# Eight squares of a feed forward on ScalarE alone, with new orders of the steps

## The diff under test

All eight squares become steps of ACT, so the POOL branch goes, and the loop lists of POOL lose `sq.1`, `sq.3`, `sq.5` and `sq.7`. No operation changes its shape or its type. Beside that the lists of all engines are ordered anew. The core of the diff (the lists of the loop around the second feed forward, and the branch):

```diff
 PE_STEPS = steps("""
...
-    scores.7 pv.4 wo.1 pv.5 l0_out.0 l0_out.1 wo.2 l0_out.2 pv.6 l0_out.3 pv.7 f0_out.0 low.0 wo.3 f0_out.1 fc.0
-    fc.1 f0_out.2 fc.2 low.1 f0_out.3 fc.3 fc.4 fc.5 fc.6 fc.7 proj.0 proj.1 proj.2 proj.3 G.0 G.1 V.0 V.1
+    pv.4 scores.7 wo.1 pv.5 l0_out.0 l0_out.1 wo.2 pv.6 l0_out.2 l0_out.3 pv.7 f0_out.0 low.0 wo.3 f0_out.1 fc.0
+    fc.1 fc.2 fc.3 f0_out.2 low.1 f0_out.3 fc.4 fc.5 fc.6 fc.7 proj.0 proj.1 proj.2 proj.3 G.0 G.1 V.0 V.1
 """)
 ACT_STEPS = steps("""
...
-    f0_hi.0 a_yrs.2 l0_out.2 l0_yrs.2 l0_out.3 f0_hi.1 l0_yrs.3 pv.6 pv.7 f0_hi.2 low.0 f1_hi.2 wo.3 f0_out.0
-    a_yrs.3 f0_out.1 f0_yrs.0 f0_hi.3 fc.0 f1_hi.3 sq.0 f0_yrs.1 sq_hi.0 fc.1 f0_out.2 fc.2 f0_yrs.2 low.1 sq.2
-    f0_out.3 sq_hi.1 f0_yrs.3 fc.3 sq_hi.2 fc.4 a_hi.0 sq_hi.3 fc.5 sq.4 sq_hi.4 fc.6 sq_hi.5 fc.7 sq.6 sq_hi.6
-    sq_hi.7 a_hi.1 a_hi.2 a_hi.3 f1_norm_y.0 G.0 f1_norm_y.1 G.1 V.0 f1_norm_y.2 V.1 f1_norm_y.3
+    f0_hi.0 f1_hi.1 l0_out.2 l0_yrs.2 f0_hi.1 pv.6 l0_out.3 l0_yrs.3 pv.7 f1_hi.2 f0_out.0 low.0 f0_hi.2 wo.3
+    f0_yrs.0 f0_hi.3 f0_out.1 a_yrs.3 f0_yrs.1 fc.0 sq.0 fc.1 f1_hi.3 fc.2 sq_hi.0 sq.2 sq.1 f0_out.2 sq_hi.1
+    f0_yrs.2 low.1 fc.3 f0_out.3 a_hi.0 sq.3 sq_hi.2 fc.4 sq_hi.3 sq.4 fc.5 fc.6 f0_yrs.3 sq.5 sq_hi.4 sq.6
+    sq_hi.5 fc.7 sq_hi.6 sq.7 sq_hi.7 a_hi.1 a_hi.2 a_hi.3 f1_norm_y.0 f1_norm_y.1 G.0 f1_norm_y.2 G.1 V.0 V.1
+    f1_norm_y.3
 """)
...
 POOL_STEPS = steps("""
-    keep.0 l0_stat.0 l0_stat.1 l0_stat.2 l0_stat.3 den.0 f1_stat.0 f1_stat.1 f0_stat.0 f0_stat.1 f0_stat.2
-    f1_stat.2 f0_stat.3 f1_stat.3 sq.1 a_stat.0 a_stat.1 sq.3 sq.5 a_stat.2 sq.7 a_stat.3 f1_ystat.0 f1_add.0
-    f1_ystat.1 f1_ystat.2 f1_add.1 f1_add.2 f1_ystat.3 f1_add.3
+    keep.0 l0_stat.0 l0_stat.1 l0_stat.2 l0_stat.3 den.0 f1_stat.0 f1_stat.1 f0_stat.0 f0_stat.1 f1_stat.2
+    f0_stat.2 f0_stat.3 f1_stat.3 a_stat.0 a_stat.1 a_stat.2 a_stat.3 f1_ystat.0 f1_ystat.1 f1_add.0 f1_add.1
+    f1_ystat.2 f1_add.2 f1_ystat.3 f1_add.3
 """)
...
-                if step == "sq":
-
-                    wait_read(pool, b, S_free, NS, S_USE[("fc", j)])
-                    pool.tensor_tensor(rl(j), rl(j), rl(j), ALU.mult) \
-                        .then_inc(sq_ready[j % 2], 1)
```

More of the change, by code:

```diff
@@ L36 @@
 PE_FIRST = steps("""
-    ssm_T.0 lin.0 l0_proj.0 l0_proj.1 qk.0 u_T.0 v_T.0 big_T.0 u_fast.0 l0_out.0 l0_out.1 big_B.0 l0_out.2
-    fc_T.0 l0_out.3 fc_T.1 pr_T.0 f0_out.0 pr_T.1 pr_scales.0 f0_out.1 u_sum.0 f0_out.2 f0_out.3 h_T.0 h_B.0 G.0
-    G.1 V.0 V.1
+    ssm_T.0 lin.0 qk.0 l0_proj.0 l0_proj.1 u_T.0 v_T.0 big_T.0 u_fast.0 l0_out.0 big_B.0 l0_out.1 fc_T.0
+    l0_out.2 fc_T.1 l0_out.3 f0_out.0 pr_T.0 pr_T.1 f0_out.1 pr_scales.0 f0_out.2 u_sum.0 f0_out.3 h_T.0 h_B.0
+    G.0 G.1 V.0 V.1
@@ L40 @@
 """)
 PE_STEPS = steps("""
-    scores.0 scores.1 scores.2 scores.3 pv.0 scores.4 pv.1 l0_proj.0 scores.5 l0_proj.1 wo.0 pv.2 scores.6 pv.3
-    scores.7 pv.4 wo.1 pv.5 l0_out.0 l0_out.1 wo.2 l0_out.2 pv.6 l0_out.3 pv.7 f0_out.0 low.0 wo.3 f0_out.1 fc.0
-    fc.1 f0_out.2 fc.2 low.1 f0_out.3 fc.3 fc.4 fc.5 fc.6 fc.7 proj.0 proj.1 proj.2 proj.3 G.0 G.1 V.0 V.1
+    scores.0 scores.1 scores.2 scores.3 pv.0 scores.4 pv.1 l0_proj.0 scores.5 l0_proj.1 pv.2 wo.0 scores.6 pv.3
+    pv.4 scores.7 wo.1 pv.5 l0_out.0 l0_out.1 wo.2 pv.6 l0_out.2 l0_out.3 pv.7 f0_out.0 low.0 wo.3 f0_out.1 fc.0
@@ L45 @@
+    fc.1 fc.2 fc.3 f0_out.2 low.1 f0_out.3 fc.4 fc.5 fc.6 fc.7 proj.0 proj.1 proj.2 proj.3 G.0 G.1 V.0 V.1
 """)
 PE_LAST = steps("""
-    scores.0 scores.1 scores.2 scores.3 pv.0 scores.4 pv.1 scores.5 wo.0 scores.6 pv.2 scores.7 pv.3 pv.4 wo.1
-    pv.5 wo.2 pv.6 pv.7 low.0 wo.3 fc.0 fc.1 fc.2 low.1 fc.3 fc.4 fc.5 fc.6 fc.7 proj.0 proj.1 proj.2 proj.3
+    scores.0 scores.1 scores.2 scores.3 pv.0 scores.4 pv.1 scores.5 pv.2 scores.6 wo.0 scores.7 pv.3 pv.4 wo.1
+    pv.5 wo.2 pv.6 pv.7 low.0 wo.3 fc.0 fc.1 fc.2 fc.3 low.1 fc.4 fc.5 fc.6 fc.7 proj.0 proj.1 proj.2 proj.3
@@ L49 @@
 """)
 ACT_FIRST = steps("""
[L51 to L55, removed]
+    ssm_T.0 l0_hi.0 l0_hi.1 softplus_A.0 l0_hi.2 lin.0 w_hi.0 l0_hi.3 pr_sums.0 l0_proj.0 l0_proj.1 abs.0 qk.0
@@ L56 @@
+    exp.0 ln.0 fc_sums.0 dA.0 ct.0 wo_scale.0 u_T.0 v_T.0 l0_out.0 l0_yrs.0 u_fast.0 l0_out.1 l0_yrs.1 l0_out.2
+    f0_hi.0 w_hi.1 l0_yrs.2 fc_T.0 l0_out.3 f0_hi.1 l0_yrs.3 w_hi.2 fc_T.1 f0_hi.2 f0_out.0 f0_yrs.0 f0_hi.3
+    pr_T.0 pr_T.1 f0_out.1 pr_scales.0 f0_yrs.1 a_hi.0 w_hi.3 f0_out.2 w_hi.4 f0_yrs.2 f0_out.3 u_sum.0 f0_yrs.3
+    a_hi.1 a_hi.2 a_hi.3 G.0 G.1 V.0 V.1
 """)
 ACT_STEPS = steps("""
-    scores.0 p_hi.0 scores.1 l0_hi.0 l0_hi.1 p_hi.1 l0_hi.2 scores.2 p_hi.2 pv.0 l0_hi.3 scores.3 pv.1 p_hi.3
@@ L59 @@
-    l0_proj.0 scores.4 p_hi.4 l0_proj.1 abs.0 exp.0 ln.0 wo.0 a_yrs.0 dA.0 pv.2 ct.0 scores.5 p_hi.5 scores.6
-    pv.3 p_hi.6 pv.4 f1_hi.0 wo.1 a_yrs.1 scores.7 p_hi.7 pv.5 l0_out.0 l0_yrs.0 l0_out.1 l0_yrs.1 f1_hi.1 wo.2
-    f0_hi.0 a_yrs.2 l0_out.2 l0_yrs.2 l0_out.3 f0_hi.1 l0_yrs.3 pv.6 pv.7 f0_hi.2 low.0 f1_hi.2 wo.3 f0_out.0
-    a_yrs.3 f0_out.1 f0_yrs.0 f0_hi.3 fc.0 f1_hi.3 sq.0 f0_yrs.1 sq_hi.0 fc.1 f0_out.2 fc.2 f0_yrs.2 low.1 sq.2
-    f0_out.3 sq_hi.1 f0_yrs.3 fc.3 sq_hi.2 fc.4 a_hi.0 sq_hi.3 fc.5 sq.4 sq_hi.4 fc.6 sq_hi.5 fc.7 sq.6 sq_hi.6
@@ L64 @@
-    sq_hi.7 a_hi.1 a_hi.2 a_hi.3 f1_norm_y.0 G.0 f1_norm_y.1 G.1 V.0 f1_norm_y.2 V.1 f1_norm_y.3
+    scores.0 p_hi.0 l0_hi.0 scores.1 p_hi.1 l0_hi.1 scores.2 l0_hi.2 pv.0 l0_hi.3 p_hi.2 scores.3 l0_proj.0
+    p_hi.3 pv.1 scores.4 l0_proj.1 abs.0 exp.0 ln.0 p_hi.4 wo.0 pv.2 a_yrs.0 ct.0 scores.5 scores.6 p_hi.5 dA.0
+    pv.3 pv.4 p_hi.6 scores.7 wo.1 a_yrs.1 f1_hi.0 pv.5 p_hi.7 l0_out.0 l0_out.1 l0_yrs.0 wo.2 l0_yrs.1 a_yrs.2
+    f0_hi.0 f1_hi.1 l0_out.2 l0_yrs.2 f0_hi.1 pv.6 l0_out.3 l0_yrs.3 pv.7 f1_hi.2 f0_out.0 low.0 f0_hi.2 wo.3
@@ L65 @@
+    f0_yrs.0 f0_hi.3 f0_out.1 a_yrs.3 f0_yrs.1 fc.0 sq.0 fc.1 f1_hi.3 fc.2 sq_hi.0 sq.2 sq.1 f0_out.2 sq_hi.1
+    f0_yrs.2 low.1 fc.3 f0_out.3 a_hi.0 sq.3 sq_hi.2 fc.4 sq_hi.3 sq.4 fc.5 fc.6 f0_yrs.3 sq.5 sq_hi.4 sq.6
+    sq_hi.5 fc.7 sq_hi.6 sq.7 sq_hi.7 a_hi.1 a_hi.2 a_hi.3 f1_norm_y.0 f1_norm_y.1 G.0 f1_norm_y.2 G.1 V.0 V.1
+    f1_norm_y.3
 """)
 ACT_LAST = steps("""
-    scores.0 p_hi.0 scores.1 p_hi.1 scores.2 p_hi.2 scores.3 pv.0 scores.4 pv.1 p_hi.3 p_hi.4 wo.0 scores.5
-    a_yrs.0 pv.2 p_hi.5 f1_hi.0 scores.6 p_hi.6 pv.3 scores.7 pv.4 wo.1 a_yrs.1 pv.5 p_hi.7 f1_hi.1 wo.2 a_yrs.2
@@ L69 @@
-    pv.6 f1_hi.2 pv.7 low.0 wo.3 a_yrs.3 f1_hi.3 fc.0 fc.1 sq.0 sq_hi.0 fc.2 low.1 sq_hi.1 sq.2 fc.3 sq_hi.2
-    fc.4 sq_hi.3 fc.5 sq.4 sq_hi.4 fc.6 sq_hi.5 fc.7 sq.6 sq_hi.6 sq_hi.7 f1_norm_y.0 f1_norm_y.1 f1_norm_y.2
-    f1_norm_y.3
+    scores.0 p_hi.0 scores.1 scores.2 p_hi.1 pv.0 p_hi.2 scores.3 p_hi.3 scores.4 pv.1 p_hi.4 scores.5 pv.2
+    p_hi.5 wo.0 scores.6 a_yrs.0 p_hi.6 pv.3 scores.7 pv.4 f1_hi.0 wo.1 a_yrs.1 pv.5 p_hi.7 f1_hi.1 wo.2 a_yrs.2
+    pv.6 f1_hi.2 pv.7 low.0 wo.3 a_yrs.3 fc.0 f1_hi.3 fc.1 sq.0 fc.2 sq_hi.0 sq.1 low.1 sq.2 sq_hi.1 fc.3
@@ L72 @@
+    sq_hi.2 sq.3 fc.4 sq_hi.3 fc.5 sq.4 fc.6 sq_hi.4 sq.5 sq.6 fc.7 sq_hi.5 sq.7 sq_hi.6 sq_hi.7 f1_norm_y.0
+    f1_norm_y.1 f1_norm_y.2 f1_norm_y.3
 """)
 DVE_FIRST = steps("""
-    l0_stat.0 l0_stat.1 ssm_norm.0 l0_stat.2 take.0 l0_lo.0 l0_lo.1 l0_stat.3 v_norm.0 l0_lo.2 w_lo.0 l0_lo.3
-    b_center.0 pr_scale.0 o_center.0 lin_center.0 A_coef.0 delta.0 cum.0 biggest.0 fc_scale.0 num.0 rden.0
-    u_gate.0 z.0 wo_center.0 s.0 w.0 big_diag.0 xs.0 fc_sign.0 l0_res.0 f0_stat.0 scales.0 l0_res.1 f0_lo.0
@@ L77 @@
-    pr_sign.0 f0_stat.1 l0_res.2 f0_stat.2 w_lo.1 l0_res.3 f0_lo.1 f0_stat.3 f0_lo.2 u_parts.0 f0_lo.3 f0_res.0
-    a_stat.0 w_lo.2 f0_res.1 w_lo.3 a_stat.1 f0_res.2 a_lo.0 v_parts.0 a_stat.2 f0_res.3 h_bound.0 a_stat.3
-    h_one.0 a_lo.1 a_lo.2 a_lo.3 w_lo.4 h_scale.0 G.0 G.1 V.0 V.1
+    l0_stat.0 ssm_norm.0 l0_stat.1 take.0 l0_lo.0 l0_stat.2 l0_stat.3 l0_lo.1 l0_lo.2 A_coef.0 l0_lo.3 v_norm.0
+    w_lo.0 b_center.0 pr_scale.0 o_center.0 lin_center.0 pr_sign.0 delta.0 cum.0 fc_scale.0 num.0 u_gate.0
@@ L80 @@
+    biggest.0 rden.0 z.0 wo_center.0 s.0 w.0 xs.0 big_diag.0 fc_sign.0 scales.0 l0_res.0 f0_stat.0 l0_res.1
+    f0_stat.1 f0_lo.0 l0_res.2 f0_stat.2 w_lo.1 l0_res.3 f0_lo.1 w_lo.2 f0_stat.3 f0_lo.2 f0_res.0 f0_lo.3
+    a_stat.0 u_parts.0 f0_res.1 a_stat.1 a_lo.0 f0_res.2 a_stat.2 f0_res.3 a_stat.3 a_lo.1 a_lo.2 w_lo.3 a_lo.3
+    h_bound.0 v_parts.0 h_one.0 w_lo.4 h_scale.0 G.0 G.1 V.0 V.1
 """)
 DVE_STEPS = steps("""
-    l0_stat.0 scores.0 scores.1 l0_stat.1 p_lo.0 l0_stat.2 rinv.0 rinv.1 scores.2 p_lo.1 l0_lo.0 l0_lo.1
@@ L83 @@
[L83 to L87, removed]
@@ L88 @@
-    f0_res.3 sq_lo.2 a_stat.2 sq_lo.3 a_stat.3 sq_lo.4 a_lo.0 sq_lo.5 proj.0 sq_lo.6 sq_lo.7 a_lo.1 a_lo.2
-    proj.1 a_lo.3 proj.2 f1_ystat.0 proj.3 f1_ystat.1 f1_ystat.2 G.0 f1_ystat.3 G.1 V.0 V.1
+    scores.0 l0_stat.0 scores.1 l0_stat.1 p_lo.0 l0_stat.2 scores.2 rinv.0 p_lo.1 l0_lo.0 l0_lo.1 l0_stat.3
```

(31 more changed lines are left out.)

## The computation

```python
x = x + _layernorm(_L0_attn_ref(_layernorm(x), ...))   # a state space scan, "l0"
x = x + _layernorm(_L0_ffn_ref(_layernorm(x), ...))    # a linear layer, "f0"
x = x + _layernorm(_L1_attn_ref(_layernorm(x), ...))   # attention, "a"
x = x + _layernorm(_L1_ffn_ref(_layernorm(x), ...))    # the second feed forward, "f1"
...
        h = _bitlinear(x, w_fc) + gate * (x @ v.T @ fast_b.T @ u.T)
        r = jnp.maximum(h, 0.0)
        return _bitlinear(r * r, w_proj)
```

## Where the time went without the edit

| what | value |
|---|---|
| median of 3 runs | 536.98 us (535.37 to 538.64) |
| the profiled execution, its own time | 536.78 us |
| its span in the trace | 534.9 us |
| PE busy | 458.3 us (86%) |
| DVE busy | 430.6 us (81%) |
| ACT busy | 369.3 us (69%) |
| POOL busy | 177.4 us (33%) |
| chain that ended last, by engine | PE 42%, DVE 27%, ACT 11%, issue 8%, DMA 8%, POOL 2% |

### One profiled run, no edit

How to read it: one execution, slowest core, us unless ns; L and a number is a source line. 1 busy time by engine, 2 the same in 40 slices (tenths; PEclk the granted TensorE clock), 3 DMA queues, 4 the chain that set the end, 5 groups by cost and what they waited for, 6 DMA issues and landing times.

```text
span 534.9 us, 9080 instructions
## 1 busy us (share of the span) xinstructions
PE 458.3 (86%) x2940; PEld 302.5 (57%) x2940; DVE 430.6 (81%) x1014; ACT 369.3 (69%) x805; POOL 177.4 (33%) x284
## 2 busy tenths in 40 slices
PE   2429846899899999899899998998999999988892
PEld 1115632556675586466775674666855865675372
DVE  7698982797998976989999967989999767666562
ACT  5634952479679955877789935896799556664962
POOL 3562240110043646301335644110435450001346
PEclk9965686999989999999899999999999999999998
DMA  7600425096374042484442152853740416474102
GB/s 266 176 1 0 61 45 133 0 153 126 59 138 80 1 93 106 111 164 82 94 83 55 20 137 78 161 113 59 137 78 0 78 39 138 79 122 77 20 1 78
DMA packets 139637, 46.05 MB, mean 86 GB/s; under 512 B 135677, under 2 KB 135870, under 8 KB 139358
## 3 DMA queue, kind: packets, MB, share of 16 engines
q1 hardware_dynamic: 139614, 45.77, 40.7%
HBM read 8.00 MB, written 4.19 MB: 23 GB/s over the span
## 4 chain that ended last, share of the span: by engine, by line
PE 42%; DVE 27%; ACT 11%; issue 8%; DMA 8%; POOL 2%; SPq 0%; POOLq 0%; DVEq 0%; ACTq 0%
PE ps_S L636 18%; PE ps_T L636 11%; PE ps_T L757 4%; DVE nmax L1442 4%; PE ps_F L636 4%; DMA xT_f<-xn_f 3%; DVE xn_f L1311 3%; DVE pre L1372 2%; DMA xT_b<-xn_b 2%; PE ps_T L761 2%; PE ps_F L698 2%; DVE st_l L1282 2%; ACT pr L1019 2%; ACT r L1029 2%; DVE xn_b L1319 1%
## 5 line engine op out<-in xcount | busy, mean ns | idle before, releaser
L636 PE MATMUL ps_S<-xT_a,gT 128*128 128x512 f16 x384 | 86.9, 379 | 5.9 <-ACT pr L979 5.9
L636 PE MATMUL ps_S<-xT_b,t_fc 128*128 128x512 f16 x256 | 65.8, 378 | 2.5 <-DVE tT L1438 2.1
L636 PEld LDWEIGHTS ps_S<-xT_a,gT 128*128 128x128 f16 x384 | 36.8, 98 | 49.1 <-ACT pr L979 8.2
L757 PE MATMUL ps_T<-vv,pT 128*128 128x256 f16 x512 | 61.2, 273 | 2.0 <-DVE on L1453 1.0
L636 PE MATMUL ps_T<-t_pr,r 128*128 128x256 f16 x512 | 57.1, 273 | 2.1 <-DVE r L1469 2.1
L757 PEld LDWEIGHTS ps_T<-vv,pT 128*128 128x128 f16 x512 | 49.5, 98 | 13.5 <-DVE on L1453 1.9
L636 PEld LDWEIGHTS ps_T<-t_pr,r 128*128 128x128 f16 x512 | 49.8, 98 | 9.6 <-DVE r L1469 2.9
L1526 POOL TENSOR_TENSOR ve_f<-power_f,ln_eps 128x2 f32<-128x2 f32 x32 | 9.2, 287 | 134.8 <-DVE xn_b L1319 89.6
L979 ACT ACTIVATE pr<-ps_S,nmax,c_qk 128x1024 f32<-128x1024 f32 x32 | 38.4, 1199 | 17.4 <-DVE nmax L1445 16.8
L1427 DVE TENSOR_TENSOR p_part<-pr,p_part 128x1024 f16<-128x1024 f32 x32 | 38.8, 1212 | 5.6 <-ACT p_part L986 5.6
L636 PEld LDWEIGHTS ps_S<-xT_b,t_fc 128*128 128x128 f16 x256 | 24.2, 97 | 32.6 <-issue 2.8
(11 more groups left out here) (253 smaller groups left out, 1041.8 us busy)
## 6 DMA issues: line engine op xcount, KB each, us to landing
xin<-in_x SPq DMA_DIRECT2D x8, 512.0 KB, 4.1
out<-xb SPq DMA_DIRECT2D x16, 256.0 KB, 2.2
r<-in_pr_w SPq DMA_DIRECT2D x1, 1024.0 KB, 7.9
r<-in_fc SPq DMA_DIRECT2D x1, 1024.0 KB, 9.9
pT<-p_part SPq DMA_TRANSPOSE x64, 3.2
xT_f<-xn_f SPq DMA_TRANSPOSE x32, 3.3
xb<-in_vo SPq DMA_DIRECT2D x1, 512.0 KB, 3.8
xb<-in_qk SPq DMA_DIRECT2D x1, 512.0 KB, 5.1
```

What stands on the lines that cost most here:

```text
L636: last = pe.matmul(dst, lhsT, rhs, start=(n == 0), stop=(n == len(terms) - 1))
L757: pe.matmul(out, pT[:, j % 2, HI, q, :], vv[:, r, q, :], start=(q == 0 and r == HI), stop=False)
```

## On the chip

Change in run time: +2.5%.

The changed kernel took 551.60 us (median of 4 runs, 550.96 to 552.91) beside 537.81 us (4 runs, 535.37 to 541.68) of the kernel before: a ratio of 1.0247, 95% interval 1.0191 to 1.0303. The spans of the profiled executions are 549.4 and 534.9 us.

A forecast was written before the change was run, and what follows sets the result against it. It took PE and ACT to be full together in the loop's second feed forward: about 10 us for three passes plus about 2 for the last sequence, less 5 credit, giving 544 us, range 531 to 552.

The forecast's parts named there:

- The price of a square, and the idle time that could take it up: Loop's second feed forward: a square costs ACT 1.053 us, four about 4.2 us per pass; 0.56 us idle can't hold them.
- The loop passes: Second feed forward in three loop passes: ACT's added squares, less POOL's saved 2.26 us, net 3 to 3.6 us each, about 10 us.
- The last sequence: Second feed forward of the last sequence: ACT's 2.27 us idle takes up about half of 4.2 us; about 2 us more.
- the credit of 5 us for DVE's stalls and the new orders: DVE's stalls beside POOL's squares disappear, about three a pass; with new orders elsewhere, an estimated gain of 5 us in all.
- The strongest way to the other side: Before the feed forward: without DVE's stalls it starts over 5 us earlier per pass; about 528 us; faster by over 0.5%: 0.22.

## Review

### Why the prediction was right in its direction and too low in its size

**The main cause** is that ACT had no time left where the four squares went. From the first relu to the last rest of the second feed forward, ACT was busy 27.54 of 28.10 us before the change and 30.48 of 30.70 us after it, in each of three loop passes. Putting the squares on ACT with the old lists unchanged cost 14.9 us (554.49 us beside 539.55), as much as the whole change (551.60 beside 537.81, 13.8 us). Four more operations of a square's size per pass on top of the changed kernel lengthened each pass's stage by another 3.6 to 4.5 us, for 4.2 us of work. The new lists are a second cause beside it: with the added squares cut to two of 1024 columns, so that ACT has time left, the changed kernel still took 548.24 us. The two costs don't add up: the squares cost 14.9 us in the old lists and the new lists 8.7 us without the squares' work, but both together 13.8 us.

**The price of a square, and the idle time that could take it up: right.** I said that PE and ACT were both full and that the 0.56 us of idle time would not hold 4.2 us. The squares took 1.052 us each after the change. "ScalarE: Activation LUTs" of the Trainium skill, in its section "What ACT_TABLE_LOAD costs", gives 186 ns and 0.833 ns per element for an operation with immediate scale and bias, about 1.04 us for 1024 elements (an estimate from that page), and an overlap of some 93 ns between neighbours. The trace agrees: copy 6 and square 7, of 1.05 us each, count 0.95 us each in the chain of waits of the changed kernel, as the next operation starts before they end.

**The loop passes: the right mechanism, a little oversized.** I took 3 to 3.6 us for each of three passes, about 10 us in all; they came out at 2.6 to 2.7 us each, 7.9 us. ACT's busy time in a pass's stage rose by 2.9 us only (27.54 to 30.48), and by 3.4 us (to 30.95) with the squares moved in the old lists, where the stage holds the same other operations as before. So four squares add less than their 4.2 us; the overlap of neighbours is part of that. In the new lists some small steps of ACT leave the stage besides.

**The last sequence: undersized, 2 us predicted, 5.4 us measured.** I took 2.27 us of idle time of ACT, between 502.50 and 518.40 us, to hold half of the added work. Most of that time lay where no square can use it. ACT's last copies of the kernel before (start, us, what) end at 516.73 us, and 1.67 of the 2.27 us stand behind them:

```profile
514.65 2.08 ACT L1029 ACTIVATE r<-pr 128x1024 f16<-128x1024 f32 x2
```

So the added work went into the stage whole: ACT's busy time there rose by 4.45 us (21.87 to 26.32), of which 0.90 us is a normalisation that the new lists move behind the first relu. ACT's idle time rose too, from 2.1 to 3.1 us. With the squares on ACT but the old lists kept, this stage grew by only 2.9 us, to 26.9 us; with the new lists and the added squares cut to two columns it grew by 4.4 us, to 28.4 us. So here it isn't ACT's work alone: the new lists lengthen this stage too (and shorten the stretch ahead of it by 1.6 us). They put all four blocks of the first half ahead of the second low rank product on PE, and PE then waits for what DVE makes of that product (timeline of PE, changed kernel; the idle time before and its releaser in brackets):

```profile
514.01 1.12 PE L637 MATMUL ps_S<-xT_b,t_fc 128*128 128x512 f16 x4 [2.79 <-DVE tT L1439]
514.92 0.63 PE L637 MATMUL ps_S<-tT,u_parts 96*128 96x512 bf16 x1
515.35 1.91 PE L637 MATMUL ps_S<-xT_b,t_fc 128*128 128x512 f16 x4
517.05 0.63 PE L637 MATMUL ps_S<-tT,u_parts 96*128 96x512 bf16 x1
517.48 1.39 PE L637 MATMUL ps_S<-xT_b,t_fc 128*128 128x512 f16 x4
518.71 0.38 PE L637 MATMUL ps_S<-tT,u_parts 96*128 96x512 bf16 x1
```

```profile
514.00:518.00 4.00, 3.99 (x12) 1.54 (x13) 2.22 (x2) 3.04 (x5) 0.00 (x0) 0.60 0.00 0
```

After 2.79 us without work the mean granted clock of the next 4 us is 0.60, between its levels of 1.2 and 2.4 GHz, and four matmuls take 1.91 us that took 1.03 us at 1.00. ACT waited 0.95 and 0.27 us for them. That this costs the last stage about a microsecond is read from the trace; no run took it away alone.

**The step that failed: the credit of 5 us for DVE's stalls and the new orders.** I forecast +7 us: 10 for the passes, 2 for the last sequence, less this credit. The measured change is +13.8 us. Between the two traces (14.5 us) the three terms came out at 7.9, 5.4 and about 1 us more (all time outside the stages) in place of 10, 2 and -5, so the credit is the largest miss. That the sum without it, +12 us, comes near the measured change is partly luck, since the passes were put too high and the last sequence too low. I saw rightly that POOL's squares hold DVE up (2.11 us for an operation of 0.42 us) and that about 5 us of DVE time per pass would disappear. But DVE's time was hidden behind ACT. With POOL's squares cut to two columns in the kernel before (which leaves work out), DVE was relieved of 4.9 us in a pass's stage, and the kernel took 538.21 us beside 539.55, a ratio of 0.9987 (0.9954 to 1.0021). The medians differ by 1.3 us, which can't be told from noise; the interval reaches to a gain of 2.5 us. A row of the page before pointed to it (24 of the 32 rest operations, in which DVE subtracts ACT's f16 copy from the square; busy us, mean ns | idle before, what ended it):

```profile
L1469 DVE TENSOR_TENSOR r<-pr,r 128x1024 f16<-128x1024 f32 x24 | 29.5, 1234 | 9.0 <-ACT r L1029 8.6
```

These rests waited 8.6 us for ACT's copies, while ACT's copies waited for POOL alone, 1.0 us over the span, and never for DVE.

"GPSIMD Engine Reference" of the Trainium skill, in its section "1. Specifications", says that GpSimd shares its SBUF interfaces with VectorE and that operations of VectorE with two SBUF inputs contend with it. The trace agrees: both operations that were stretched (0.42 to 2.11 us and 1.23 to 2.76 us) read two SBUF inputs. It doesn't follow that the kernel gains when the contention goes.

**The new orders gave no gain as a credit either.** Outside the second feed forward the changed kernel is about 1 us worse in sum. With the four added squares cut to two columns, the new lists still took 548.24 us, 8.7 us above the kernel before: they bring waits of their own, which ACT's load mostly covers in the changed kernel. What in the lists makes those waits in the loop isn't settled; moving one normalisation and one low rank product back to their places in the old lists made it worse (558.35 us).

**The strongest way to the other side** was that DVE's stalls were what delayed everything, and that without them the feed forward would start over 5 us earlier in a pass. In the changed kernel the stretch ahead of its first relu grew by about 1 to 2 us in each pass. The two runs that removed DVE's stalls without loading ACT, one in the old lists and one in the new (both with the odd squares cut to two columns), gave 538.21 and 548.24 us, and neither is near the 528 us of that case.

### What to carry to other kernels

Before work is moved to an engine, take its busy time in the stage in which the work lands, not over the span: ACT was 69% busy over the span and 98% busy there. An engine that is stalled by another (DVE here) is worth relieving only if something waits for it last; credit nothing for relief that the chain of waits doesn't show. And lists of steps that are run strictly in order are made for one division of the work: judge a new division and new lists separately, and expect that a mixture can be worse than either. Here the new lists with POOL's squares were (563.80 us); the old lists with ACT's squares can't be told from the full change (ratios 1.0294 and 1.0247, with intervals that overlap).

### What the runs showed that was not expected

PE's granted clock fell after some of the short waits that the change and the experiments brought: after 2.79 us idle the mean clock was 0.60 for 4 us, and after 3.47 us idle it was 0.76 and 64 matmuls took 10.02 us, against 7.16 us. But the length of the wait doesn't decide it. In the kernel with the squares moved in the old lists the same 64 matmuls took 7.16 us behind a wait of 2.13 us in a loop pass, and 8.81 us behind one of 2.15 us in the last sequence (PE's timeline; the wait in brackets):

```profile
430.72 7.16 PE L637 MATMUL ps_T<-t_pr,r 128*128 128x256 f16 x64 [2.13 <-DVE r L1470]
531.57 8.81 PE L637 MATMUL ps_T<-t_pr,r 128*128 128x256 f16 x64 [2.15 <-DVE r L1470]
```

With ACT's added work doubled they took 7.16 us behind a wait of 3.33 us and 10.02 us behind one of 3.47 us. What decides it isn't shown by these runs. So a wait on another engine can cost PE more than the wait itself, but not each time.

The price of the squares depends on the lists. In the old lists the kernel with all squares on ACT took 16.3 us more than the one in which POOL squares two columns (554.49 against 538.21 us). In the new lists the four added squares cost only some 3 to 5 us (551.60 against 548.24 with two columns, on two chips whose kernels before differ by 1.7 us), since the new lists' waits already held most of that time.
